# The lookup weights of a product-key memory: chunks of 4 by 32 keys, one selection matmul in the lower rows of the array and one in the upper, and the comparison of keys with places laid out with the keys innermost

### What is the reference?

```python
def _L1_ffn_ref(x, Wq_pk, pk_keys, Wq, keys_table, values_table, Wo):
    DIM, HEADS, NUM_KEYS, NUM_KV, PK_TOPK, FINAL_TOPK = 64, 8, 64, 64 ** 2, 16, 16
    def _pk(x, Wq_pk, pk_keys):
        q = (x @ Wq_pk).reshape(b, n, P, HEADS, DIM_KEY).transpose(2, 0, 1, 3, 4)
        sim = jnp.einsum('pbnhd,pkhd->pbnhk', q, pk_keys)
        scores, idx = jax.lax.top_k(sim, PK_TOPK)
        index = (idx[0][..., :, None] + NUM_KEYS * idx[1][..., None, :]).reshape(b, n, HEADS, 256)
        score = (scores[0][..., :, None] + scores[1][..., None, :]).reshape(b, n, HEADS, 256)
        final_scores, pk_idx = jax.lax.top_k(score, FINAL_TOPK)
        return jax.nn.softmax(final_scores, axis=-1), jnp.take_along_axis(index, pk_idx, axis=-1)
    q = (x @ Wq).reshape(b, n, HEADS, DIM) * DIM ** (-0.5)
    kv_scores, indices = _pk(x, Wq_pk, pk_keys)
    ind = indices + NUM_KV * head
    k = jnp.einsum('bnhk,bnhkd->bnhd', kv_scores, keys_table[ind])
    v = jnp.einsum('bnhk,bnhkd->bnhd', kv_scores, values_table[ind])
    ...                       # causal softmax attention of q, k, v within each sequence, then @ Wo
```

### Which lines change?

A chunk covers 4 x 32 keys in place of 2 x 64, so the table is laid out anew by the host. `find_e` takes 96 rows (32 keys of side 0 in three bf16 parts) and then 48 rows (16 keys of side 1 in three parts, partitions 0 to 47). `find_d` takes 64 rows (32 ranks of each side, partitions 64 to 127 of the same tile). The wait of `find_d` moves ahead of the second matmul of `find_e`, so that these two follow each other at once. GpSimd no longer writes a third part four times over (L1495) but copies the ranks in four operations; the transposes of a block need the ranks from the second one on. In the comparison the keys are the innermost axis, and the tree of minima halves the axis ahead of it.

```diff
+    BLOCKS_BY_CHUNK = {0: 2, 4: 4, 16: 5, 20: 6}
...
-        pick_a, pick_b = s.sb("pick_a", [P, P], BF16), s.sb("pick_b", [P, 8, P], BF16)
-        pick_d = s.sb("pick_d", [P, CHUNKS, P], BF16)
+        pick_s, pick_e = s.sb("pick_s", [96, P], BF16), s.sb("pick_e", [48, 4, P], BF16)
+        pick_d = s.sb("pick_d", [P, 8, P], BF16)
-        step_i, step = s.sb("step_i", [TP, KEYS, TOP], I32), s.sb("step", [TP, KEYS, TOP], I16)
+        step_i, step = s.sb("step_i", [TP, KEYS], I32), s.sb("step", [TP, KEYS], I16)
-        match = s.sb("match", [TP, TILES, 2, KEYS, TOP], I16)
+        match = s.sb("match", [TP, TILES, 2, TOP, KEYS], I16)
...
+        ranks = s.sb("ranks", [TP, TILES, 2, KEYS], BF16)
+        src_s, src_v = s.sb("src_s", [TP, TILES, 2, 96], BF16), s.sb("src_v", [TP, TILES, 4, P], BF16)
+        mov_s = [s.sb(f"mov_s{p}", [96, 2, TK], BF16) for p in range(2)]
+        mov_v = [s.sb(f"mov_v{p}", [P, 4, TK], BF16) for p in range(2)]
...
-                st.done(nc.gpsimd.tensor_tensor(src_b[:, :, :, 0:64], bc(rest0[:].unsqueeze(2), [TP, TILES, 4, KEYS]),
-                                                bc(src_a[:, :, KEYS:P].unsqueeze(2), [TP, TILES, 4, KEYS]),
-                                                ALU.subtract))
+                st.done(nc.gpsimd.tensor_tensor(src_s[:, :, :, 64:96], rest0_h, src_s[:, :, :, 32:64], ALU.subtract))
...
+                pool.wait_ge(ranked, m + 1)
                 pool.wait_ge(split_ready, m + 1)
+                pool.sem_inc(waited_p, 1)
+                for half in range(2):
+                    nc.gpsimd.tensor_copy(src_v[:, :, 2 * half:2 * half + 2, 64:96],
+                                          ranks[:, :, 0, :].rearrange("p t (h i) -> p t h i", h=2)).then_inc(copied, 1)
+                for half in range(2):
+                    nc.gpsimd.tensor_copy(src_v[:, :, half:half + 3:2, 96:128],
+                                          ranks[:, :, 1, :].rearrange("p t (h i) -> p t h i", h=2)).then_inc(copied, 1)
...
-            def find_e(m, b, c):
-                k = CHUNKS * m + c
-                if c % 8 == 0:
-                    pe.wait_ge(block_kept, 6 * m + 2 + c // 8)
+            def find_e(m, b, c, known=()):
+                k, half = CHUNKS * m + c, c // 4 % 2
+                if c in BLOCKS_BY_CHUNK:
+                    pe.wait_ge(block_kept, 6 * m + BLOCKS_BY_CHUNK[c])
                 reach(pe, exped, k - 1)
-                nc.tensor.matmul(e_bank[:, c % 2, 0:TK], pick_a[:], mov_a[b % 2][:], start=True, stop=False)
-                nc.tensor.matmul(e_bank[:, c % 2, 0:TK], pick_b[0:112, c % 8, :], mov_b[b % 2][0:112, c // 8, :],
+                nc.tensor.matmul(e_bank[:, c % 2, 0:TK], pick_s[:], mov_s[b % 2][:, half, :], start=True, stop=False)
+                if known:
+                    reach(pe, masked, CHUNKS * known[0] + known[2] - 1)
+                nc.tensor.matmul(e_bank[:, c % 2, 0:TK], pick_e[:, c % 4, :], mov_v[b % 2][0:48, c // 8, :],
                                  start=False, stop=True).then_inc(e_made, 1)
 
             def find_d(m, b, c):
-                k = CHUNKS * m + c
-                if c == 0:
-                    pe.wait_ge(block_kept, 6 * m + 6)
+                k, half = CHUNKS * m + c, c // 4 % 2
                 reach(pe, masked, k - 1)
-                nc.tensor.matmul(d_bank[:, c % 2, 0:TK], pick_d[:, c, :], mov_d[b % 2][:], start=True,
-                                 stop=True).then_inc(d_made, 1)
+                nc.tensor.matmul(d_bank[:, c % 2, 0:TK], pick_d[D:P, 4 * (c // 8 % 2) + c % 4, :],
+                                 mov_v[b % 2][D:P, 2 * (c // 16) + half, :], start=True, stop=True) \
+                    .then_inc(d_made, 1)
...
-                    if part == 5:
-                        pe.wait_ge(ranked, n + 2)
+                    if part == 1:
+                        pe.wait_ge(copied, 4 * n + 8)
                     turn_block(b + 1, part, m1 if part % 2 else m2)
...
-                    wide = [TP, 2, KEYS, TOP]
-                    st.done(nc.vector.tensor_tensor(match[:, c], bc(code[:, c].unsqueeze(2), wide),
-                                                    bc(step[:].unsqueeze(1), wide), ALU.bitwise_xor))
+                    wide = [TP, 2, TOP, KEYS]
+                    st.done(nc.vector.tensor_tensor(match[:, c], bc(code[:, c].unsqueeze(3), wide),
+                                                    bc(step[:].unsqueeze(1).unsqueeze(1), wide), ALU.bitwise_xor))
                 elif c < 6:
-                    two = match[:, 2 * c - 8:2 * c - 6].rearrange("p t s k r -> p (t s k) r")
+                    two = match[:, 2 * c - 8:2 * c - 6].rearrange("p t s r k -> p (t s) r k")
                     st.done(nc.vector.tensor_tensor(two[:, :, 0:8], two[:, :, 0:8], two[:, :, 8:16], ALU.min))
                 else:
-                    every, half = match[:].rearrange("p t s k r -> p (t s k) r"), 4 >> (c - 6)
+                    every, half = match[:].rearrange("p t s r k -> p (t s) r k"), 4 >> (c - 6)
...
-                        reach(dve, block_made, 6 * m)
-                        nc.vector.tensor_tensor(src_d[:].rearrange("p t s k -> p (t s k)"), every[:, :, 0],
+                        reach(dve, copied, 4 * m)
+                        nc.vector.tensor_tensor(ranks[:].rearrange("p t s k -> p (t s) k"), every[:, :, 0],
                                                 every[:, :, 1], ALU.min).then_inc(ranked, 1)
...
-    out["memory"] = memory.reshape(8, 32, P, 2 * C).transpose(0, 2, 1, 3)
+    out["memory"] = memory.reshape(8, 4, 4, 4, 2, 32, 2 * C).transpose(0, 3, 5, 1, 4, 2, 6).reshape(8, P, 32, 2 * C)
```

More of the change, by code:

```diff
@@ L1415, in memory_attention @@
         sims_made, sims_kept, chosen, z_ready = (s.sem(n) for n in ("sims_made", "sims_kept", "chosen", "z_ready"))
-        split_ready, ranked, block_made, block_kept = (s.sem(n) for n in ("split_ready", "ranked", "block_made",
-                                                                        "block_kept"))
+        split_ready, ranked, copied, block_made, block_kept = (s.sem(n) for n in ("split_ready", "ranked", "copied",
+                                                                                "block_made", "block_kept"))
         kv_kept, q_made, q_kept, v_made, v_kept = (s.sem(n) for n in ("kv_kept", "q_made", "q_kept", "v_made", "v_kept"))
@@ L1459, in _ @@
             st = Steps(pool, steps_p)
-            for t in (pick_a, pick_b, pick_d, eye, future):
+            for t in (pick_s, pick_e, pick_d, eye, future, src_v):
                 st.done(nc.gpsimd.memset(t[:], 0.0))
-            st.done(nc.gpsimd.iota(step_i[:], pattern=[[32, KEYS], [0, TOP]], base=0, channel_multiplier=0))
+            st.done(nc.gpsimd.iota(step_i[:], pattern=[[32, KEYS]], base=0, channel_multiplier=0))
             st.then(nc.gpsimd.iota(ramp_i[:], pattern=[[0, TILES], [1, TOP]], base=0, channel_multiplier=0))
-            for base in (0, -KEYS):
-                st.then(nc.gpsimd.affine_select(out=pick_a[:], in_=pick_a[:], compare_op=ALU.not_equal, fill=1.0,
-                                                base=base, pattern=[[0, 2], [-1, KEYS]], channel_multiplier=1))
+            for part in range(3):
+                st.then(nc.gpsimd.affine_select(out=pick_s[:], in_=pick_s[:], compare_op=ALU.not_equal, fill=1.0,
+                                                base=-32 * part, pattern=[[0, 4], [-1, 32]], channel_multiplier=1))
+                st.then(nc.gpsimd.affine_select(out=pick_e[:], in_=pick_e[:], compare_op=ALU.not_equal, fill=1.0,
+                                                base=-16 * part, pattern=[[-1, 16], [0, 32]], channel_multiplier=1))
@@ L1467, in _ @@
             st.then(nc.gpsimd.affine_select(out=pick_d[:], in_=pick_d[:], compare_op=ALU.not_equal, fill=1.0,
-                                            base=0, pattern=[[0, KEYS], [-1, KEYS]], channel_multiplier=1))
+                                            base=-64, pattern=[[0, 32], [-1, 32]], channel_multiplier=1))
             st.then(nc.gpsimd.affine_select(out=pick_d[:], in_=pick_d[:], compare_op=ALU.not_equal, fill=1.0,
-                                            base=-KEYS, pattern=[[-1, KEYS], [0, KEYS]], channel_multiplier=1))
@@ L1471, in _ @@
[L1471 to L1476, removed]
+                                            base=-96, pattern=[[-1, 32], [0, 32]], channel_multiplier=1))
@@ L1483, in split @@
             def split(m, parity, st):
-                mine, quarters = sims[parity], [TP, TILES, 4, 16]
-                wide = [TP, TILES, KEYS]
+                mine, halves, groups = sims[parity], [TP, TILES, 2, 32], [TP, TILES, 4, 16]
+                first = mine[:, :, 0, :].rearrange("p t (h i) -> p t h i", h=2)
+                rest0_h, rest1_g = (x[:].rearrange("p t (g i) -> p t g i", g=n) for x, n in ((rest0, 2), (rest1, 4)))
+                moved_g = moved[:].rearrange("p t (g i) -> p t g i", g=4)
```

(52 more changed lines are left out.)

### What did one profiled run look like?

How to read it: one execution, slowest core, us unless ns; L and a number is a source line. 1 busy time by engine, 2 the same in 40 slices (tenths; PEclk the granted TensorE clock), 3 DMA queues, 4 the chain that set the end, 5 groups by cost and what they waited for, 6 DMA issues and landing times. The chain is left out here.

```text
span 7112.8 us, 111585 instructions
## 1 busy us (share of the span) xinstructions
PE 5569.4 (78%) x34553; PEld 3201.6 (45%) x34553; DVE 5162.5 (73%) x13435; ACT 2476.5 (35%) x5808; POOL 1419.0 (20%) x1111
## 2 busy tenths in 40 slices
PE   2433333344659999999999999999999978977868
PEld 1100013222534444444444444444444458866767
DVE  8798998655668777777777787877777745546653
ACT  3312110000224444444444444444444432323333
POOL 2242330477021111111112111111111100002000
PEclk6555555577769999999999999999999965568979
DMA  0000000000000000000000000000000000000000
GB/s 6 2 0 0 0 0 17 3 5 4 2 14 1 4 10 1 14 1 1 13 1 13 1 1 14 1 4 11 1 13 1 1 9 4 4 7 5 0 11 6
DMA packets 38646, 36.29 MB, mean 5 GB/s; under 512 B 29234, under 2 KB 32244, under 8 KB 37748
## 3 DMA queue, kind: packets, MB, share of 16 engines
q1 hardware_dynamic: 28916, 27.72, 1.4%
q0 software_dynamic: 9216, 2.08, 0.5%
HBM read 28.35 MB, written 1.43 MB: 4 GB/s over the span
## 5 line engine op out<-in xcount | busy, mean ns | idle before, releaser
L1538 PE MATMUL me_kv<-me_weight,me_table 128*128 128x484 f32 x4096 | 2081.8, 590 | 17.8 <-DVE me_weight L1818 10.2
L1818 DVE SCALAR_TENSOR_TENSOR me_weight<-me_d_bank,me_raw 128x484 f32<-128x484 f32 x2048 | 1348.7, 659 | 767.0 <-issue 377.5
L1715 ACT ACTIVATE me_raw<-me_e_bank 128x484 f32<-128x484 f32 x2048 | 1174.0, 573 | 1543.2 <-PE me_e_bank L1521 1529.1
L1538 PEld LDWEIGHTS me_kv<-me_weight,me_table 128*128 128x128 f32 x4096 | 694.3, 190 | 231.4 <-issue 88.7
L1520 PE MATMUL me_e_bank<-me_mov_a,me_pick_a 128*128 128x484 bf16 x2048 | 756.0, 369 | 14.1 <-ACT me_raw L1715 9.6
L1521 PE MATMUL me_e_bank<-me_mov_b,me_pick_b 112*128 112x484 bf16 x2048 | 759.8, 371 | 0.0
L1529 PE MATMUL me_d_bank<-me_mov_d,me_pick_d 128*128 128x484 bf16 x2048 | 755.6, 369 | 0.3 <-DVE me_weight L1818 0.3
L605 PE MATMUL ma_banks<-ma_bc_parts,ma_pick 96*128 96x484 bf16 x512 | 229.0, 603 | 489.9 <-DVE ma_state L764 414.6
L1488 POOL TENSOR_TENSOR me_shift<-me_lowest,me_log_total 121x4 f32<-121x4 f32 x64 | 13.7, 215 | 2956.2 <-ACT me_log_total L1740 2956.2
L1521 PEld LDWEIGHTS me_e_bank<-me_mov_b,me_pick_b 112*128 112x128 bf16 x2048 | 200.5, 98 | 634.0 <-issue 634.0
L1827 DVE TENSOR_TENSOR me_match<-me_code,me_step 121x2048 int16<-121x2048 int16 x256 | 419.0, 1637 | 0.1
(11 more groups left out here) (642 smaller groups left out, 9461.5 us busy)
## 6 DMA issues: line engine op xcount, KB each, us to landing
me_table<-in_memory SPq DMA_DIRECT2D x32, 512.0 KB, 3.8
gw_src_rows<-src_table,gw_src_at POOLq DMA_INDIRECT x144, 2.4
gw_dst_rows<-dst_table,gw_dst_at POOLq DMA_INDIRECT x144, 2.3
gt_dst_i<-in_L_ffn_edge_index SPq DMA_DIRECT2D x1, 1024.0 KB, 5.1
gt_src_i<-in_L_ffn_edge_index SPq DMA_DIRECT2D x1, 1024.0 KB, 7.4
re_plain<-in_L_ffn_W SPq DMA_DIRECT2D x2, 512.0 KB
pw_xT<-in_xT SPq DMA_DIRECT2D x1, 1000.0 KB, 4.6
out<-h SPq DMA_DIRECT2D x1, 968.0 KB
```

The source lines that it names most:

```text
L1538: ins = nc.tensor.matmul(kv[:, b % 2, 0:TK], table[:, c, :], weight[:, c % 4, :], start=(c == 0), stop=(c == CHUNKS - 1))
L1715: nc.scalar.activation(raw[:, c % 4, :], e_bank[:, c % 2, 0:TK], ACT.Exp).then_inc(exped, 1)
L1818: nc.vector.scalar_tensor_tensor(out=weight[:, c % 4, :], in0=d_bank[:, c % 2, 0:TK], scalar=15.5, in1=raw[:, c % 4, :], op0=ALU.is_le, op ...
```

### How long did it take before?

| | before |
|---|---|
| median of 3 runs | 7116.48 us (7110.02 to 7122.65) |
| the profiled execution's own time | 7114.61 us |
| its span | 7112.8 us |
| TensorE matmul, weight load | 5569.4 us (78%), 3201.6 us (45%) |
| VectorE | 5162.5 us (73%) |
| ScalarE | 2476.5 us (35%) |
| GpSimd | 1419.0 us (20%) |
| weights times table, L1538, x4096 | 2081.8 us |
| the three selection matmuls, L1520, L1521, L1529, x2048 each | 756.0, 759.8, 755.6 us |
| comparison of keys with places, L1827, x256 | 419.0 us |

### What happened to the run time?

Change in run time: +0.57%.

The changed kernel took 7152.93 us (median of 5 runs, 7147.82 to 7154.85) beside 7110.02 us for the kernel before on the same chip: 1.0057 of it, 95% interval 1.0043 to 1.0072. It is slower by 43 us, where the forecast was 6780 us. The profiled execution's span is 7146.0 us.

The account below looks back on a forecast made before the run. TensorE was taken to bound the stage, busy 991 of 1000 us. 7116 - 420 (overlap) + 64 (slower comparison) + about 20 (uneven chunks) = 6780 us, range 6710 to 6940.

Parts of the forecast that it names:

- the forecast's terms for TensorE (-420 and +20 us): Selection stage: overlap takes 0.205 us from each of 2048 chunks, 420 us; uneven chunks add about 20 us.
- 64 us of loss: Chunks 0 to 8 of an item: VectorE about 1 us more, TensorE 1.8 us less; some 1 us an item lost.
- a load that fails to run ahead: Selection matmuls: if only the weight load fails to run ahead, 0.1 us a chunk remains, some 6950 us.
- 2.2 us in place of 1.63 us: VectorE's four comparisons an item: one element a step instead of about two, 2.2 us each, plus 2.2 us an item.
- The row that the forecast gave for it: Last minimum before the change, rows one element long: 1.08 us for 512 elements, against 1.63 us for 2048.
- the 1.2 us forecast: VectorE's last two minima, now with long rows, save about 1.2 us an item.
- The strongest way to the other side: Matmuls don't overlap, TensorE keeps 1.43 us, comparison stretches chunks 0 to 8 by about 1 us an item: 7180 us; slower: 0.08.
- The rest of the kernel: Everything outside the terms for the selection matmuls and the comparison: claimed unchanged.

### Why was the prediction wrong?

The forecast was 6780 us, a gain of some 330 us; measured were 7152.93 us against 7110.02 us, a loss of 43 us. The main cause of the miss is that changing between full-array and half-array matmuls costs more than the overlap of two of them saves. What turns the small gain that is left into a loss is the new layout of the comparison. With the comparison alone put back to its old layout the kernel took 7064.54 us beside 7114.44 us before: a gain of 50 us where the forecast's terms for TensorE (-420 and +20 us) made 400. That is 350 of the 373 us between forecast and result. The comparison was put at 64 us of loss and measured 88 us, which is the rest.

**Main cause: the overlap saves 0.205 us a chunk and the delays of three weight loads cost 0.30 us.** A chunk (128 rows of the table) needs three selection matmuls and the fp32 table matmul, and the change lets the second and third selection matmul run side by side in 48 and 64 rows of the array. The sum took 0.205 us, one distance between two starts, out of each of 2048 chunks and left all else on TensorE as it was. The two matmuls do overlap, 0.01 us apart. What failed is the step that this distance goes and nothing comes in its place. Ahead of the pair, behind it and across the two passes of the table matmul the starts are 0.10, 0.09 and 0.11 us further apart, because a weight load no longer runs under the matmul ahead. With both matmuls put back over all 128 rows a chunk in which TensorE does nothing else took 1.43 us again, against 1.53 us with the overlap. With the third alone in 64 rows, so that nothing overlaps, it took 1.73 us, 0.30 us above 1.43. So a plain chunk gets -0.205 + 0.30 = +0.095 us. The forecast did name a load that fails to run ahead, as 0.1 us a chunk and 6950 us (0.1 us in 2048 chunks on top of 6780 us would be 6985 us); there are three such delays and not one.

The trace of the kernel before showed this already, in a chunk where a 64-row projection of the attention follows the third selection matmul of 128 rows; these rows were not used:

```profile
4027.41 0.37 PE L1529 MATMUL me_d_bank<-me_mov_d,me_pick_d 128*128 128x484 bf16 x1
4027.71 1.02 PE L1604 MATMUL me_m<-xT,me_wq 64*64 64x484 f32 x2
```

The distance is 0.30 us where the table matmul, of 128 rows, follows at 0.21 us. The Trainium skill, "TensorEngine Tiling (Array Packing)", section "Key Properties", says that changing the tiling mode, and not just the tile, drains TensorE. The traces agree that a change of mode costs (0.30 in place of 0.21 us) and a change of tile does not (0.01 us between the starts of the pair). What they show of the size is about the load's own length, 0.10 us for a bf16 load and some 0.20 us in all for the fp32 table matmul, and the next matmul still starts 0.30 us after one whose modelled end is at 0.37 us.

The pair gains where TensorE has other work in the chunk. Where 64-row steps of the attention follow it, the switch was paid before the change too, and the chunk fell by 0.29 us (2.19 to 1.90 us in the second chunk of an item). With the old comparison put back, of the 32 chunks of an item 17 lose 0.09 to 0.10 us, six with transposes change by at most 0.03 us, three gain 0.10 us and six gain 0.29 us. That leaves 56.85 - 56.52 = 0.33 us in the median item, 21 us in 64 items, where the forecast's -420 us are 6.6 us an item. About as much again comes from five long items. The stage works head after head, eight items each, and at five changes of head TensorE stands idle for some microseconds, with a granted clock of 0.50 (1.2 GHz) behind it. Together these items exceeded the median item by 42 us before and by 21 us with the old comparison put back. The stage also starts sooner (first table matmul at 2062.5 us and not 2074.0 us). No run shows what these two parts come from. With all 128 rows, and so without any overlap, the excess at the changes of head was smaller too, 24 us in place of 42, so it isn't owed to the overlap alone.

**What decides the sign: the comparison's new layout takes back more than is left.** It was foreseen that the comparison of keys with places, which VectorE makes four times an item, with one operand repeated along the innermost axis, would take 2.2 us in place of 1.63 us; it takes 2.28 us in most cases and 2.39 us in the mean. The 1.63 us is a mean as well: in the kernel before, about half of the comparisons took 1.21 to 1.22 us and the longest 3.04 us, so that the shortest went from 1.21 to 2.27 us. The row that the forecast gave for it, 1.08 us for 512 elements, is another operation with rows of one element, and by itself it gives no 2.2 us. The minima behind the comparison got shorter (1.08 to 0.68 us and 1.08 to 0.41 us), 1.07 us an item together, near the 1.2 us forecast. VectorE's work grew by 5270.3 - 5162.5 = 108 us, 1.7 us an item where about 1 us was put. The direction of the term was right and its size too small: 64 us were put down, and 88 us lie between the kernels with the new and the old comparison (7152.93 and 7064.54 us). They lie in chunks 4 to 6 of an item (counted from 0), which went from 2.40, 1.53 and 1.84 us to 2.77, 1.90 and 2.53 us: there a comparison and a weighing together, or a minimum and a weighing, keep VectorE busy without a gap, and TensorE waits 0.3 to 0.6 us for the weighing. Beside a gain of 420 us the term looked small; beside the real one of 50 us it decides the sign.

**The two compound.** In the median item, the new comparison with all 128 rows costs 57.81 - 56.85 = 0.96 us against the kernel before, and with half rows 57.95 - 56.52 = 1.43 us. Read the other way, half rows save 0.33 us with the old comparison and lose 0.14 us with the new one. This takes the rest of the change to cost nothing in such an item: all its chunks but 4 to 6 took the same time before and with all 128 rows. Chunks 4 and 6 of an item take 2.77 and 2.53 us with half rows and 2.77 and 2.54 us with full ones: VectorE sets the pace there, and what the half rows save on TensorE is worth nothing.

**The strongest way to the other side** was given as no overlap and a slower comparison, 7180 us. The time is near by luck: the overlap is there, and it is the three load delays that eat it. The clock holds (granted 1.00 from 3000 to 4000 us). The rest of the kernel is not quite unchanged: in the profiled runs the first table matmul starts at 2059.2 us in place of 2074.0 us, and what follows the last selection matmul takes 6 us more.

### What carries over to other kernels?

A single pair of half-array matmuls between full-array ones pays two switches for one overlap and lost 0.095 us here. From 0.205 us saved by a pair and 0.30 us for the way there and back, two pairs in a row would gain about 0.11 us; this is an estimate, and no run has it. Before changing an operand's shape, look in the trace for any place where the two shapes already follow each other, and read the distance of the starts there. When one change speeds the bounding engine and slows the next one, price the second with the first in place: the two engines' sums by chunk, not the mean busy share (782 of 1000 us of VectorE before), tell where the gain ends.

### What did the runs show of the hardware?

- A weight load for 48 or 64 rows starts with its own matmul when a 96- or 128-row matmul is ahead, and so does one for 128 rows behind 64: 0.30 us from start to start in place of 0.20 to 0.21 us, and 0.92 in place of 0.81 us across the two passes of the fp32 matmul. Matmuls of 96, 112 and 128 rows follow each other at 0.20 to 0.21 us.
- Two bf16 matmuls of 484 columns in rows 0 to 47 and 64 to 127, in different banks, start within 0.01 us of each other. Side by side they last 376 and 375 ns in the mean; the one of 64 rows with nothing beside it lasts 376 ns, and those of 96 to 128 rows 369 to 371 ns.
- The int16 comparison of 2048 elements takes 1.21 us at its shortest with both operands moving along the innermost axis and 2.28 us with one repeated there. The Trainium skill, "Vector Engine (DVE) Microarchitecture Reference", section 5.1 "Performance modes — why throughput varies by op and dtype", has an element read 16 times by an operation with two sources of 2 bytes at 1x. The trace agrees, here with an element read 64 times: 2048 elements take 1.9 times as long as with both operands moving.
- GpSimd's work for an item, which runs beside the comparisons, takes longer with the new comparison: over the run 1670.6 us against 1347.2 us with the old one, instructions being the same 1368. One conversion of 256 elements a partition (L1497) takes 2.33 us in the median in place of 1.17 us. That this cost the kernel time isn't shown.
